# Moving row sums and a transposed copy from VectorE to ScalarE, and the V copy from ScalarE to VectorE, in a layer of attention and a quantised projection with two layer norms

## The chip, the cores and the metric

The kernel runs on all 8 cores of one Trainium2 chip, the same program on each. Two cores share a batch entry: each computes keys and values for all of its 4096 rows and the output for 2048 of them (four blocks of 512 rows, interleaved so that both cores have the same causal work). The metric is the device time of the slowest core in microseconds (us). TensorE is called PE below, VectorE DVE, ScalarE ACT, GpSimd POOL and SyncE SP, as in the profile.

## The reference

```python
def _layernorm(x, axis=-1, eps=1e-5):
    m = jnp.mean(x, axis=axis, keepdims=True)
    v = jnp.var(x, axis=axis, keepdims=True)
    return (x - m) / jnp.sqrt(v + eps)
# x: (4, 4096, 1024), 16 heads of 64, W_qkv: (3072, 1024), W_o: (1024, 1024)
def _L0_attn_ref(x, W_qkv, W_o):
    qkv = jnp.einsum('bsi,oi->bso', x, W_qkv)
    Q, K, V = jnp.split(qkv, 3, axis=-1)
    ...
    Q, K = (apply_rope(Q), apply_rope(K))
    scores = jnp.einsum('bhqd,bhkd->bhqk', Q, K) / jnp.sqrt(jnp.float32(d_k))
    scores = jnp.where(causal, scores, -jnp.inf)
    attn = jax.nn.softmax(scores, axis=-1)
    out = jnp.einsum('bhqk,bhkd->bhqd', attn, V)
    ...
    return jnp.einsum('bsi,oi->bso', out, W_o)
def _L0_ffn_ref(x, ternary_weight, bias, act_scale):
    scale = jnp.maximum(act_scale, 1e-05)
    x_int = jnp.clip(jnp.round(x / scale), -QB, QB)     # QB = 127
    x_dq = jnp.nan_to_num(x_int * scale, nan=0.0, posinf=10000.0, neginf=-10000.0)
    w = ternary_weight.astype(jnp.float32) - 1.0
    return jnp.einsum('bsi,oi->bso', x_dq, w) + bias
x = _layernorm(x + _L0_attn_ref(x, W_qkv, W_o), axis=-1)
x = _layernorm(x + _L0_ffn_ref(x, ternary_weight, bias, act_scale), axis=-1)
```

## The kernel before, in words

All work is issued through `Sched` (L30). Each step names its engine ("T" is PE, "V" DVE, "SC" ACT, "G" POOL, "SY" SP), what it reads and what it writes. The scheduler derives semaphore waits from these names and does not reorder: each engine runs its steps in the order in which the code adds them. A step that waits thus holds up all later steps of its engine.

There are three phases, with a barrier between them.

**Projections** (to about 620 us). Weights are turned by transposing DMAs, then 12 blocks of 512 rows of x are processed: 8 for keys and values, 4 for queries. A K block (`emit_proc`) runs over eight head pairs p. For each pair, `emit_rope_proj` multiplies on PE into pA or pB (L312, 8 matmuls), ACT copies the result to kraw (L318), PE swaps halves (L320) and ACT copies that to ksw (L324). `emit_rope_tail` then rotates on DVE: t2b (L333), t1b (L336) and krot (L339), and SP stores krot to k_scr (L391). There is one krot buffer, so the next krot waits until that store has landed; kraw and ksw have two buffers each. The tail of a pair is added one pair later. After each odd p, `emit_vproj` projects V for 128 rows: 16 matmuls into pC (L364), a copy of pC into v_stg (L374, on ACT), and a store to v_scr by SP (L379). There is one pC and one v_stg. Beside this PE transposes the next block's x (L293), which ACT copies to x_T (L298), and POOL loads the x after that (L283).

**Attention** (to about 1461 us). For 32 pairs of a block of 512 queries and a head pair: scores on PE, Exp on ACT, masks on DVE, and the product with V on PE. The change doesn't touch it.

**Output** (from about 1463 us). 16 groups of 128 rows pass through 16 stages each (`emit_stage`); group g enters stage 0 four steps after group g-1. In a step, the older groups' stages are added first. So one period of four steps holds all 16 stages, those of four different groups. Four sets of buffers are used in turn (`bi`), and `mst` holds 16 columns of row statistics per set. The stages:

- 0: PE's first product, with w_o (L612, 16 matmuls). 1: DVE adds x and gives y1f (L621).
- 2: DVE sums the rows of y1f (L625), ACT sums the squares (L628, a Square with accumulation over the row, its elementwise result going to the unused buffer sqb). 3: three tiny DVE operations give mean and variance (L633 scales the sum by 1/D). 4: Ln and Exp on ACT (L647, L651) give the inverse deviation.
- 5: DVE normalises into ylnf (L661) and divides by the scale (L665). 6: ACT casts to int32 and back (L669, L671). 7: DVE rounds and clips in five operations (L674 to L688), giving xq_bf.
- 8: PE transposes xq_bf (L693, 8 of them, into pT), DVE copies pT to xq_T (L697). 9: PE's second product, with the ternary weights (L702, 16 matmuls) and the bias (L710, 2).
- 10: DVE adds the residual (L716). 11 to 14: the second layer norm in the same way (L721, L724; L729 and two more; L743, L747; L752, L757). 15: SP stores the result.

The accumulation of stage 2 has this form before the change:

```python
s.add("SC", (lambda bi, moff: lambda sc: sc.activation(
    sqb[bi % 2][:], y1f[bi][:], ACTF.Square, scale=1.0 / float(np.sqrt(D)),
    accum_out=mst[:, moff + 3:moff + 4]))(bi, moff), ...)
```

Of the kernel before, what the change touches and what calls it, by code (L numbers as in the profile page):

```python
# [9 lines left out]
ALU = mybir.AluOpType  # L10
ACTF = mybir.ActivationFunctionType
AX = mybir.AxisListType.X

B, S, D, H, DK = 4, 4096, 1024, 16, 64
# [100 lines left out]
def build_nc():  # L115
# [27 lines left out]
    with es:  # L143
# [30 lines left out]
        with contextlib.ExitStack() as ph:  # L174
# [23 lines left out]
            s = Sched(CH, KS)  # L198
# [7 lines left out]
                                                 op0=ALU.max), reads=["sc_sb"], writes=["sc_sb"])  # L206
            s.add("V", lambda v: v.reciprocal(sc_sb[0:1, 2:3], sc_sb[0:1, 1:2]),
                  reads=["sc_sb"], writes=["sc_sb"])
            s.add("V", lambda v: v.memset(onesb[:], 1.0), writes=["onesb"])
            s.add("V", lambda v: v.tensor_scalar(biasb[:], bias_row[:], sc_sb[0:1, 2:3], None,  # L210
                                                 op0=ALU.mult),
                  reads=["bias_row", "sc_sb"], writes=["biasb"])
            s.add("T", lambda t: t.matmul(pA[:, 0:512], ones_f[0:1, 0:128], bias_row[0:1, 0:512],
                                          start=True, stop=True, skip_group_check=True),
                  reads=["ones_f", "bias_row"], writes=["pA"])
# [3 lines left out]
                  reads=["ones_f", "bias_row"], writes=["pA"])  # L219
            s.add("T", lambda t: t.matmul(pB[:, 0:1], ones_f[0:1, 0:128], sc_sb[0:1, 1:2],  # L220
                                          start=True, stop=True, skip_group_check=True),
                  reads=["ones_f", "sc_sb"], writes=["pB"])
            s.add("T", lambda t: t.matmul(pB[:, 1:2], ones_f[0:1, 0:128], sc_sb[0:1, 2:3],
                                          start=True, stop=True, skip_group_check=True),
                  reads=["ones_f", "sc_sb"], writes=["pB"])
            s.add("V", lambda v: v.tensor_copy(bias_bc[:], pA[:, :]),
                  reads=["pA"], writes=["bias_bc"])
            s.add("V", lambda v: v.tensor_copy(sprime_bc[:], pB[:, 0:1]),
                  reads=["pB"], writes=["sprime_bc"])
            s.add("V", lambda v: v.tensor_copy(rs_bc[:], pB[:, 1:2]),  # L230
                  reads=["pB"], writes=["rs_bc"])
# [21 lines left out]
            for ji, (src, row, dst, dkey, blk, base, ot, is_t) in enumerate(wjobs):  # L253
# [4 lines left out]
                    writes=["w_sti"])  # L258
# [102 lines left out]
            def emit_vproj(t8, i4, bi):  # L361
                for ic in range(8):
# [10 lines left out]
                dstv = v_stg[:].rearrange("p (j e k) -> p j e k", j=8, e=2)[:, :, :, 0:64]  # L373
                s.add("SC", (lambda dstv, srcv: lambda sc: sc.copy(dstv, srcv))(  # L374
                    dstv, srcv), reads=["pC"], writes=["v_stg"])
# [177 lines left out]
        with contextlib.ExitStack() as ph:  # L553
# [46 lines left out]
            def emit_stage(g16, st):  # L600
# [23 lines left out]
                elif st == 2:  # L624
                    s.add("V", (lambda bi, moff: lambda v: v.reduce_sum(  # L625
                        mst[:, moff + 1:moff + 2], y1f[bi][:], axis=AX))(bi, moff),
                        reads=[f"y1f{bi}"], writes=[f"mst{bi}"])
                    s.add("SC", (lambda bi, moff: lambda sc: sc.activation(  # L628
# [3 lines left out]
                elif st == 3:  # L632
                    s.add("V", (lambda bi, moff: lambda v: v.tensor_scalar(  # L633
                        mst[:, moff + 2:moff + 3], mst[:, moff + 1:moff + 2], 1.0 / D, None,
                        op0=ALU.mult))(bi, moff),
                        reads=[f"mst{bi}"], writes=[f"mst{bi}"])
                    s.add("V", (lambda bi, moff: lambda v: v.scalar_tensor_tensor(
# [53 lines left out]
                elif st == 8:  # L691
                    for c in range(8):
# [3 lines left out]
                            reads=[f"xq_bf{bi}", "identb"], writes=["pT"])  # L696
                    s.add("V", (lambda bi: lambda v: v.tensor_copy(xq_T[bi][:], pT[:, :]))(bi),  # L697
                          reads=["pT"], writes=[f"xq_T{bi}"])
# [21 lines left out]
                elif st == 11:  # L720
                    s.add("V", (lambda bi, moff: lambda v: v.reduce_sum(  # L721
                        mst[:, moff + 9:moff + 10], y1f[bi][:], axis=AX))(bi, moff),
                        reads=[f"y1f{bi}"], writes=[f"mst{bi}"])
                    s.add("SC", (lambda bi, moff: lambda sc: sc.activation(  # L724
# [3 lines left out]
                elif st == 12:  # L728
                    s.add("V", (lambda bi, moff: lambda v: v.tensor_scalar(  # L729
                        mst[:, moff + 10:moff + 11], mst[:, moff + 9:moff + 10], 1.0 / D, None,  # L730
                        op0=ALU.mult))(bi, moff),
                        reads=[f"mst{bi}"], writes=[f"mst{bi}"])
                    s.add("V", (lambda bi, moff: lambda v: v.scalar_tensor_tensor(
# [134 lines left out]
```

How the kernel before makes its waits and increments, by code:

```python
            def body(eng):  # L90
                waited = {}
                for e2, n2 in barrier.items():
                    if e2 != name and n2 > 0:
                        eng.wait_ge(sem_of(e2).h, n2)
                        waited[e2] = n2
                for e, fn, waits, tagname in self.steps:
                    if e != name:
                        continue
                    for we, wn in waits:
                        if wn > waited.get(we, 0):
                            eng.wait_ge(sem_of(we).h, wn)
                            waited[we] = wn
                    ins = fn(eng)
                    c = sem_of(tagname)
                    ins.then_inc(c.h, c.step)
# [669 lines left out]
            @block.sync  # L775
            def _(sy):
                sy.wait_ge(KS["out"].h, KS["out"].n)
```

## Time and profile before

| what | value |
|---|---|
| median of 2 runs | 1794.66 us (1791.52 to 1797.79) |
| profiled execution | 1793.22 us |
| its slowest core (core 5), first to last instruction | 1791.6 us |
| its other cores | 1776.6 to 1788.3 us |
| busy of 1791.6 us, core 5 | PE 1144.9, ACT 957.7, DVE 612.6, POOL 30.6 |

Busy times are of one core over the whole span and mix the three phases, so they say little about any one of them. A trace lists for every instruction its start, its duration, and in brackets the idle time of its engine before it with what ended that idle time. The granted clock is that of PE as a share of 2.4 GHz: 1.00 is the upper level, 0.50 the lower one (1.2 GHz).

### The profile page before, as it was taken

How to read it: one execution, taken by the hardware profiler on the slowest of the kernel's cores; microseconds unless marked ns; L12 is line 12 of the kernel's file. 1: busy time of each engine (PE TensorE's matmuls, PEld its weight loads, DVE VectorE, ACT ScalarE, POOL GpSimd, SP SyncE). 2: the span in 40 equal slices, each digit the busy share in tenths (PEclk: the TensorE clock that was granted, in tenths of full speed). 3: DMA queues.
4: the chain of work that ended last, by engine and by line, in shares of the span. 5: the costliest groups of instructions: out<-in, count | busy, mean ns of one | idle time of the engine just before them, and what ended most of it. 6: DMA issues, size and time to landing. Idle time of an engine off the chain costs nothing.

```text
span 1791.6 us, 18422 instructions; the slowest of 8 cores (1776.6 to 1791.6 us)
## 1 busy us (share of the span) xinstructions
PE 1144.9 (64%) x5064; PEld 378.6 (21%) x5064; DVE 612.6 (34%) x1225; ACT 957.7 (53%) x1147; POOL 30.6 (2%) x55
## 2 busy tenths in 40 slices
PE   0001788888877536677778778788888864554453
PEld 0001333333333201111111111112212111222221
DVE  0002122222233325533333232321122227767765
ACT  0001344444444336688888888888888852222221
POOL 0001000000000000000000000000000000000000
PEclk9999999999999967899999999988999987677677
DMA  9993644555443262322241323332222010112111
GB/s 107 111 169 94 109 115 104 119 123 121 103 100 74 48 116 62 109 86 93 95 112 57 111 74 112 110 111 74 74 74 74 1 47 24 47 47 71 48 47 47
DMA packets 112819, 153.31 MB, mean 86 GB/s; under 512 B 38736, under 2 KB 93008, under 8 KB 108368
## 3 DMA queue, kind: packets, MB, share of 16 engines
q1 hardware_dynamic: 65536, 113.26, 20.5%
q0 software_dynamic: 13648, 30.48, 12.0%
q10 hardware_dynamic: 33536, 8.39, 2.8%
q8 instruction: 44, 0.72, 0.2%
q14 instruction: 55, 0.45, 0.1%
HBM read 132.26 MB, written 46.14 MB: 100 GB/s over the span
## 4 chain that ended last, share of the span: by engine, by line
PE 37%; ACT 22%; DVE 14%; issue 11%; DMA 9%; another core or an unknown queue 4%; ACTq 3%; DVEq 0%; POOL 0%; SPq 0%; POOLq 0%
ACT exp_b L484 16%; PE pAV L506 8%; PE pC L364 6%; DVE exp_b L495 5%; PE pSC L469 5%; PE pR L612 4%; PE pR L702 3%; PE pA L312 3%; PE pB L312 3%; ACT kraw L318 3%; ACT recb L515 2%; DMA w_kvT<-wqkv_bf 2%; DMA maskb<-masks 2%; DMA q_scr<-krot 2%
## 5 line engine op out<-in xcount | busy, mean ns | idle before, releaser
L484 ACT ACTIVATE exp_b<-pSC 128x1024 bf16<-128x1024 f32 x640 | 606.8, 1045 | 148.9 <-PE pSC L474 143.5
L506 PE MATMUL pAV<-exp_b,v_run 128*128 128x512 bf16 x1280 | 415.6, 410 | 97.1 <-DVE exp_b L495 96.3
L495 DVE TENSOR_TENSOR exp_b<-exp_b,maskb 128x512 bf16<-128x512 bf16 x512 | 211.3, 425 | 372.3 <-ACT exp_b L484 310.3
L469 PE MATMUL pSC<-q_run,k_run 64*128 64x512 bf16 x640 | 254.0, 405 | 116.3 <-ACT exp_b L484 102.0
L474 PE MATMUL pSC<-q_run,k_run 64*128 64x512 bf16 x640 | 258.8, 413 | 0.0
L469 PEld LDWEIGHTS pSC<-q_run,k_run 64*128 64x128 bf16 x640 | 57.6, 94 | 413.7 <-issue 413.7
L506 PEld LDWEIGHTS pAV<-exp_b,v_run 128*128 128x128 bf16 x1280 | 77.4, 98 | 280.3 <-issue 280.3
L364 PE MATMUL pC<-w_kvT,x_T 128*128 128x512 bf16 x512 | 117.4, 383 | 0.0
L693 PE MATMUL pT<-identb,xq_bf 128*128 128x128 bf16 x128 | 16.2, 306 | 150.2 <-DVE mst L633 141.9
L522 DVE TENSOR_TENSOR attn_n<-pAV,recb 64x512 bf16<-64x512 f32 x32 | 21.8, 683 | 212.4 <-ACT recb L518 211.1
L267 PE MATMUL pD<-identb,w_st 128*128 128x128 bf16 x32 | 4.0, 306 | 139.8 <-DVE w_st L261 139.8
L612 PE MATMUL pR<-w_oT,attn_n 128*128 128x512 bf16 x256 | 84.1, 502 | 7.1 <-issue 7.1
L339 DVE TENSOR_TENSOR krot<-t1b,t2b 128x512 bf16<-128x512 bf16 x96 | 40.8, 425 | 137.1 <-DMA k_scr<-krot 115.2
L333 DVE TENSOR_TENSOR t2b<-kraw,cs_b 128x512 bf16<-128x512 bf16 x96 | 40.8, 425 | 132.6 <-ACT kraw L318 126.7
L374 ACT CAST v_stg<-pC 128x1024 bf16<-128x1024 f32 x32 | 32.4, 1012 | 79.7 <-PE pC L364 64.9
L259 ACT ACT_TABLE_LOAD x1 | 1.3, 1283 | 132.4 <-DMA w_kvT<-wqkv_bf 132.4
L628 ACT ACTIVATE sqb<-y1f 128x1024 f32<-128x1024 f32 x16 | 16.9, 1056 | 93.8 <-DVE mst L625 93.8
L312 PE MATMUL pA<-x_T,w_kvT 128*128 128x512 bf16 x256 | 61.9, 385 | 1.3 <-ACT x_T L298 1.3
L702 PE MATMUL pR<-w_fT,xq_T 128*128 128x512 bf16 x256 | 61.2, 394 | 1.9 <-DVE mst L656 1.0
L364 PEld LDWEIGHTS pC<-w_kvT,x_T 128*128 128x128 bf16 x512 | 49.2, 99 | 54.1 <-issue 2.4
L312 PE MATMUL pB<-x_T,w_kvT 128*128 128x512 bf16 x256 | 60.4, 378 | 0.0
L474 PEld LDWEIGHTS pSC<-q_run,k_run 64*128 64x128 bf16 x640 | 57.6, 94 | 0.0
(103 smaller groups left out, 984.6 us busy)
## 6 DMA issues: line engine op xcount, KB each, us to landing
v_scr<-v_stg SPq DMA_DIRECT2D x32, 512.0 KB, 3.5
v_run<-v_scr SPq DMA_DIRECT2D x8, 2048.0 KB, 9.4
v_run<-v_scr SPq DMA_DIRECT2D x8, 1536.0 KB, 7.7
x_tm<-x_kv POOLq DMA_DIRECT2D x8, 1024.0 KB, 11.3
k_scr<-krot SPq DMA_DIRECT2D x64, 128.0 KB, 2.5
v_run<-v_scr SPq DMA_DIRECT2D x8, 1024.0 KB, 5.6
k_run<-k_scr SPq DMA_DIRECT2D x8, 1024.0 KB, 6.0
xo<-x_own SPq DMA_DIRECT2D x16, 512.0 KB, 4.2
```

Source lines behind the costliest of these rows:

```text
L312: s.add("T", (lambda pk, wT, p, ic, xb: lambda t: t.matmul(pk[:, 0:512], wT[:, ic * 2048 + p * 128: ic * 2048 + (p + 1) * 128] if wT is w_ ...
L318: s.add("SC", (lambda pk, kr: lambda sc: sc.copy(kr[:], pk[:, 0:512]))(pk, kr), reads=[pkkey], writes=[krk])
L333: s.add("V", (lambda cs, kr: lambda v: v.tensor_tensor(t2b[:], kr[:], cs[:, 0:512], ALU.mult))(cs, kr), reads=[krk, cskey], writes=["t2b"])
L339: s.add("V", lambda v: v.tensor_tensor(krot[:], t1b[:], t2b[:], ALU.add), reads=["t1b", "t2b"], writes=["krot"])
L364: s.add("T", (lambda i4, ic, half, b: lambda t: t.matmul(pC[:, half * 512:(half + 1) * 512], x_T[b][:, ic * 512 + i4 * 128: ic * 512 + (i4 ...
L469: s.add("T", (lambda sb_, bi, t: lambda te: te.matmul(pSC[sb_][:, 0:512], k_run[bi][0:64, t * 128:(t + 1) * 128], q_run[bi][0:64, :], star ...
L474: s.add("T", (lambda sb_, bi, t: lambda te: te.matmul(pSC[sb_][:, 512:1024], k_run[bi][64:128, t * 128:(t + 1) * 128], q_run[bi][64:128, : ...
L484: s.add("SC", (lambda eb, sb_: lambda sc: sc.activation(exp_b[eb][:, :], pSC[sb_][:, :], ACTF.Exp))(eb, sb_), reads=[f"pSC{sb_}"], writes= ...
L495: s.add("V", (lambda eb, moff, half: lambda v: v.tensor_tensor(exp_b[eb][:, half * 512:(half + 1) * 512], exp_b[eb][:, half * 512:(half + ...
L506: s.add("T", (lambda eb, bi, t, hh, n, pit: lambda te: te.matmul(pAV[pit][:, hh * 512:(hh + 1) * 512], v_run[bi][:, t * 256 + hh * 128: t ...
L612: s.add("T", (lambda sl, i4, dc, half, pw: lambda te: te.matmul(pR[pw][:, half * 512:(half + 1) * 512], attn_n[:, dc * 2048 + sl * 512 + i ...
L702: s.add("T", (lambda ic, half, bi, pf: lambda te: te.matmul(pR[pf][:, half * 512:(half + 1) * 512], xq_T[bi][:, ic * 128:(ic + 1) * 128], ...
```

## The change

Four steps change their engine.

- The V copy of the projections (L374) moves from ACT to DVE.
- The row sums of stages 2 and 11 (L625, L721), two reductions on DVE, become two Identity passes with accumulation on ACT, scaled by 1/D. They stand right ahead of the Square passes and write the mean directly.
- The scalings by 1/D on DVE (L633, L729) go.
- The copy of the transposed values in stage 8 (L697) moves from DVE to ACT.

In the new file lines behind stage 3 are numbered 3 lower, those behind stage 12 six lower.

```diff
@@ emit_vproj
-                s.add("SC", (lambda dstv, srcv: lambda sc: sc.copy(dstv, srcv))(
+                s.add("V", (lambda dstv, srcv: lambda v: v.tensor_copy(dstv, srcv))(
                     dstv, srcv), reads=["pC"], writes=["v_stg"])
@@ emit_stage
                 elif st == 2:
-                    s.add("V", (lambda bi, moff: lambda v: v.reduce_sum(
-                        mst[:, moff + 1:moff + 2], y1f[bi][:], axis=AX))(bi, moff),
-                        reads=[f"y1f{bi}"], writes=[f"mst{bi}"])
+                    s.add("SC", (lambda bi, moff: lambda sc: sc.activation(
+                        sqb[bi % 2][:], y1f[bi][:], ACTF.Identity, scale=1.0 / D,
+                        accum_out=mst[:, moff + 2:moff + 3]))(bi, moff),
+                        reads=[f"y1f{bi}"], writes=["sqb", f"mst{bi}"])
                     s.add("SC", (lambda bi, moff: lambda sc: sc.activation(
                         sqb[bi % 2][:], y1f[bi][:], ACTF.Square, scale=1.0 / float(np.sqrt(D)),
...
                 elif st == 3:
-                    s.add("V", (lambda bi, moff: lambda v: v.tensor_scalar(
-                        mst[:, moff + 2:moff + 3], mst[:, moff + 1:moff + 2], 1.0 / D, None,
-                        op0=ALU.mult))(bi, moff),
-                        reads=[f"mst{bi}"], writes=[f"mst{bi}"])
...
                             reads=[f"xq_bf{bi}", "identb"], writes=["pT"])
-                    s.add("V", (lambda bi: lambda v: v.tensor_copy(xq_T[bi][:], pT[:, :]))(bi),
+                    s.add("SC", (lambda bi: lambda sc: sc.copy(xq_T[bi][:], pT[:, :]))(bi),
                           reads=["pT"], writes=[f"xq_T{bi}"])
...
                 elif st == 11:
-                    s.add("V", (lambda bi, moff: lambda v: v.reduce_sum(
-                        mst[:, moff + 9:moff + 10], y1f[bi][:], axis=AX))(bi, moff),
-                        reads=[f"y1f{bi}"], writes=[f"mst{bi}"])
+                    s.add("SC", (lambda bi, moff: lambda sc: sc.activation(
+                        sqb[bi % 2][:], y1f[bi][:], ACTF.Identity, scale=1.0 / D,
+                        accum_out=mst[:, moff + 10:moff + 11]))(bi, moff),
+                        reads=[f"y1f{bi}"], writes=["sqb", f"mst{bi}"])
...
                 elif st == 12:
-                    s.add("V", (lambda bi, moff: lambda v: v.tensor_scalar(
-                        mst[:, moff + 10:moff + 11], mst[:, moff + 9:moff + 10], 1.0 / D, None,
-                        op0=ALU.mult))(bi, moff),
-                        reads=[f"mst{bi}"], writes=[f"mst{bi}"])
```

DVE's queue in the output phase, before, from the add of stage 10 of one group to the first tiny operations behind the rounding (vch, sch, tch are the semaphores of DVE, ACT and PE):

```order
L716 SCALAR_TENSOR_TENSOR y1f<-pR,sprime_bc,ylnf 128x1024 [waits tch]
L625 TENSOR_REDUCE mst<-y1f 128x1
L721 TENSOR_REDUCE mst<-y1f 128x1 [waits vch]
L674 TENSOR_TENSOR rdl<-uf 128x1024 [waits sch]
L677 SCALAR_TENSOR_TENSOR uf<-rdl,uf 128x1024 [waits vch]
L681 TENSOR_SCALAR rdl<-rdl 128x1024 [waits vch]
L685 TENSOR_TENSOR uf<-uf,rdl 128x1024 [waits vch]
L688 TENSOR_SCALAR xq_bf<-uf 128x1024 [waits vch]
L633 TENSOR_SCALAR mst<-mst 128x1 [waits sch]
```

The same place after the change, where L713 is the former L716, and L671 to L685 are the former L674 to L688:

```order
L713 SCALAR_TENSOR_TENSOR y1f<-pR,sprime_bc,ylnf 128x1024 [waits tch]
L671 TENSOR_TENSOR rdl<-uf 128x1024 [waits sch]
L674 SCALAR_TENSOR_TENSOR uf<-rdl,uf 128x1024 [waits vch]
L678 TENSOR_SCALAR rdl<-rdl 128x1024 [waits vch]
L682 TENSOR_TENSOR uf<-uf,rdl 128x1024 [waits vch]
L685 TENSOR_SCALAR xq_bf<-uf 128x1024 [waits vch]
L634 SCALAR_TENSOR_TENSOR mst<-mst 128x1 [waits sch]
```

The two reductions between the residual add and the rounding are gone, and so is the scaling behind it.

ACT's queue over one period of the output phase, before:

```order
L647 ACTIVATE mst<-mst 128x1 [waits vch]
L651 ACTIVATE mst<-mst 128x1 [waits sch]
L743 ACTIVATE mst<-mst 128x1 [waits vch]
L747 ACTIVATE mst<-mst 128x1 [waits sch]
L669 CAST ui<-uf 128x1024 [waits vch]
L671 CAST uf<-ui 128x1024 [waits sch]
L628 ACTIVATE sqb,mst<-y1f 128x1024 [waits vch]
L724 ACTIVATE sqb,mst<-y1f 128x1024 [waits sch,vch]
```

And after:

```order
L694 COPY xq_T<-pT 128x1024 [waits tch]
L644 ACTIVATE mst<-mst 128x1 [waits vch]
L648 ACTIVATE mst<-mst 128x1 [waits sch]
L737 ACTIVATE mst<-mst 128x1 [waits vch]
L741 ACTIVATE mst<-mst 128x1 [waits sch]
L666 CAST ui<-uf 128x1024 [waits vch]
L668 CAST uf<-ui 128x1024 [waits sch]
L625 ACTIVATE sqb,mst<-y1f 128x1024 [waits vch]
L629 ACTIVATE sqb,mst<-y1f 128x1024 [waits sch]
L718 ACTIVATE sqb,mst<-y1f 128x1024 [waits sch,vch]
L722 ACTIVATE sqb,mst<-y1f 128x1024 [waits sch]
```

The copy of the transposed values now stands ahead of Ln and Exp, and each Square has an Identity pass ahead of it.

DVE's queue in a K block after the change (before it, the same rows stand there without the two of L374):

```order
L374 CAST v_stg<-pC 128x16x64 [waits ks_v_scr,tch]
L333 TENSOR_TENSOR t2b<-kraw,cs_b 128x512 [waits sch,vch]
L336 TENSOR_TENSOR t1b<-ksw,cs_b 128x512 [waits sch]
L339 TENSOR_TENSOR krot<-t1b,t2b 128x512 [waits ks_k_scr,vch]
L333 TENSOR_TENSOR t2b<-kraw,cs_b 128x512 [waits sch,vch]
L336 TENSOR_TENSOR t1b<-ksw,cs_b 128x512 [waits sch]
L339 TENSOR_TENSOR krot<-t1b,t2b 128x512 [waits ks_k_scr,vch]
L374 CAST v_stg<-pC 128x16x64 [waits ks_v_scr,tch]
```

The V copy, which waits for PE, now has the rotation of the pair just projected behind it and a krot that waits for a store ahead of it.

## Rows read from the trace of the kernel before

**Rows 1.** The page's first line and the slowest core's span and clock

```profile
span 1791.6 us, 18422 instructions; the slowest of 8 cores (1776.6 to 1791.6 us)
...
core 5: 1791.6 us, clock 0.904
```

**Rows 2.** Busy time by stretch: stretch, length, PE, PEld, DVE, ACT, POOL, clock, DMA, GB/s

```profile
330.00:410.00 80.00, 65.97 (x343) 29.71 (x342) 20.65 (x50) 35.28 (x50) 3.61 (x6) 1.00 0.49 113
1580.00:1620.00 40.00, 21.11 (x84) 8.99 (x84) 28.39 (x43) 10.40 (x20) 0.00 (x0) 0.71 0.16 53
```

**Rows 3.** The chain of waits, output phase: start, us, what

```profile
1508.18 4.37 PE pR L612 x16
1512.55 3.45 PE pR L702 x16
...
1526.73 5.32 PE pR L612 x16
...
1546.24 5.80 PE pR L612 x16
...
1566.23 4.36 PE pR L612 x16
```

**Rows 4.** Timeline, one period of the output phase: start, us, engine, line, operation

```profile
1594.18 1.28 DVE L716 SCALAR_TENSOR_TENSOR y1f<-pR,sprime_bc,ylnf 128x1024 f32<-128x1024 f32 x1 [1.72 <-PE pR L710]
1595.38 1.21 DVE L625 TENSOR_REDUCE mst<-y1f 128x1 f32<-128x1024 f32 x1
...
1597.64 1.21 DVE L674 TENSOR_TENSOR rdl<-uf 128x1024 f32<-128x1024 f32 x1
...
1603.26 1.01 PE L693 MATMUL pT<-identb,xq_bf 128*128 128x128 bf16 x8 [9.19 <-DVE mst L633]
...
1604.76 0.69 DVE L697 COPY xq_T<-pT 128x1024 bf16<-128x1024 bf16 x1 [0.30 <-PE pR L612]
...
1606.60 0.75 DVE L665 TENSOR_SCALAR uf<-ylnf,rs_bc 128x1024 f32<-128x1024 f32 x1
...
1610.18 1.23 DVE L621 TENSOR_TENSOR y1f<-pR,xo 128x1024 f32<-128x1024 f32 x1 [2.83 <-PE pR L612]
...
1614.17 1.28 DVE L716 SCALAR_TENSOR_TENSOR y1f<-pR,sprime_bc,ylnf 128x1024 f32<-128x1024 f32 x1 [1.72 <-PE pR L710]
```

**Rows 5.** Groups by line: busy us, mean ns of one, idle before

```profile
L298 ACT COPY x_T<-pD 128x1024 bf16<-128x1024 bf16 x24 | 24.4, 1016 | 10.0 <-PE pD L293 9.8
...
L628 ACT ACTIVATE sqb<-y1f 128x1024 f32<-128x1024 f32 x16 | 16.9, 1056 | 93.8 <-DVE mst L625 93.8
...
L697 DVE COPY xq_T<-pT 128x1024 bf16<-128x1024 bf16 x16 | 11.1, 692 | 1.5 <-PE pT L693 0.9 <-PE pR L612 0.6
...
L651 ACT ACTIVATE mst<-mst 128x1 f32<-128x1 f32 x16 | 3.2, 203 | 1.5
L628 ACT ACTIVATION_READ_ACCUMULATOR sqb<-y1f 128x1 f32 x16 | 3.0, 186 | 0.0
...
L628 ACT ACT_TABLE_LOAD x1 | 1.3, 1283 | 13.3 <-DVE mst L625 13.3
```

**Rows 6.** Busy time by stretch, clock third from the end, where PE is idle

```profile
1598.00:1599.00 1.00, 0.00 (x0) 0.00 (x0) 0.89 (x2) 1.00 (x2) 0.00 (x0) 0.82 0.00 0
1599.00:1600.00 1.00, 0.00 (x0) 0.00 (x0) 1.00 (x1) 0.13 (x2) 0.00 (x0) 0.50 0.00 0
```

**Rows 7.** Timeline, projections: the V copy, and one slow store

```profile
382.75 1.01 ACT L374 CAST v_stg<-pC 128x1024 bf16<-128x1024 f32 x1 [2.35 <-PE pC L364]
...
384.53 0.59 ACT L318 CAST kraw<-pA 128x512 bf16<-128x512 f32 x1 [0.77 <-PE pA L312]
...
388.90 3.62 PE L364 MATMUL pC<-w_kvT,x_T 128*128 128x512 bf16 x16
...
442.73 0.42 DVE L339 TENSOR_TENSOR krot<-t1b,t2b 128x512 bf16<-128x512 bf16 x1 [6.53 <-DMA k_scr<-krot]
...
448.06 3.62 PE L364 MATMUL pC<-w_kvT,x_T 128*128 128x512 bf16 x16
```

## The prediction

> **What bounds the kernel now.** I read the page's head and the cores first, then the busy time by stretch, then the chain of waits, and last the timeline of one repeating unit in each stretch that the change touches. The slowest core spans 1791.6 us of an execution that took 1793.22 us, so 1.6 us lie outside the span [rows 1]. [Rows 2] show two of the three phases, with different limits: in the projections (330 to 410 us) PE is busy 66 of 80 us, ACT 35 and DVE 21; in the output phase (from 1463 us on) DVE is busy 28.4 of 40 us, PE 21.1 and ACT 10.4. The attention phase between them is not edited.
>
> The output phase repeats once per group of 128 rows. In the chain, the first product of four successive groups starts at 1508.18, 1526.73, 1546.24 and 1566.23 [rows 3]: 58.05 us for three groups, 19.35 us each. [Rows 4] are one such period. The reader should see a ring that passes between DVE and PE. DVE's L716 (1594.18) is followed by the two reductions (L625 at 1595.38, L721 behind it) and by the rounding group, L674 at 1597.64 up to L688. When that ends PE can start the eight transposes (L693, 1603.26), 9.19 us after its last matmul. Behind them PE runs the next group's first product (L612), then the second one (L702); DVE waits 2.83 us for the first (L621) and 1.72 us for the second (L716, 1614.17), and the ring is closed. So DVE is in the ring from L716 to L688, PE from the transposes to the second product, and whatever else DVE and ACT do must only fit beside PE's part.
>
> **The reductions (stages 2 and 11).** Both leave DVE. They stand between L716 and L674, on the ring. L674 began 2.26 us after L625 (1597.64 - 1595.38), and L625 began 1.20 us after L716. L674 reads nothing of L716, so it can take L625's place and the ring loses 2.26 us. Which L674 gain? Those of groups 1 to 14 have both reductions ahead, 14 x 2.26 = 31.6 us. That of group 15 has one, half of it, 1.1. That of group 0 had its input only when the reduction beside it was ending, so it gains nothing.
>
> **Their replacement on ACT.** Each becomes an Identity pass with accumulation, priced as the Square beside it: 1.056 plus 0.186 us for reading the accumulator, some 1.29 us from one to the next [rows 5]. ACT then does per group four such passes (5.2), the transposed copy (1.0), two casts (2.1) and four tiny ones (0.8): 9.1 us. The ring is then 19.35 - 2.26 = 17.1 us, so ACT stays half idle. Lateness: the passes of stage 2 start after L621, those of stage 11 after L716. The latter end 1.28 + 2 x 1.29 = 3.9 us after L716's start, and DVE reads their results only after L688, which lies more than 6 us behind L716. Hidden. If that cover were gone, each pass would cost 1.29 us a period. The two scalings by 1/D (0.15 us each) lay beside the transposes and save nothing, except on the chains of the first and the last group, where no other group is beside them: 0.4 us together.
>
> **The transposed copy (stage 8).** DVE's copy takes 0.692 us. ACT's same form (L298, 128x1024 bf16 out of PSUM) takes 1.016 [rows 5]. It is queued on ACT ahead of Ln and Exp of stage 4, for which DVE's stage 5 (L656, L661, L665) waits. Counted from the transposes' start T: the copy started at T+1.50 (1604.76). On ACT it ends at T+2.5, Ln and Exp (0.203 each, 0.3 apart) at T+3.1, and stage 5 at about T+5.2, where L665 ended at T+4.1 (1607.35). L621 behind it began at T+6.92, and in the period with the shortest first product (4.37 instead of 5.80) would at about T+5.5. So the copy's detour still ends 0.3 to 1.7 us before PE does. Cost in the ring 0; without that cover, up to 1.1 us a period. Only for groups 14 and 15 is there no first product to hide it: 2 x 0.33 = 0.7 us lost.
>
> A rule of the Trainium skill speaks against both moves (ScalarE: Activation LUTs, Rules for kernel authors: elementwise work belongs on VectorE, which is up to about three times faster in bf16). The rows agree in direction, 1.016 against 0.692. If such lengths decided, the kernel would lose 16 x 0.33 = 5 us on the copies; by the ring above they are hidden, and a busy engine is relieved.
>
> **The clock in the ring.** Transposes and the start of the first product run at the lower level (1.2 of 2.4 GHz): of the idle time before them the granted clock was 0.82 in 1598 to 1599 us and 0.50 in the next, 4.6 us after the last matmul [rows 6]. The idle time will be 9.19 - 2.26 = 6.9 us, still longer, so I expect the same fall. How long the low level lasts differs: the first product takes 4.37, 5.32 or 5.80 us, 5.16 in the mean. I take this mean again. The bounds, if every group got the shortest or the longest, are 15 x (5.16 - 4.37) = 12 us less and 15 x 0.64 = 10 us more; a mix lies between.
>
> **The V copy (L374).** 32 copies move from ACT to DVE. Nothing is gained on ACT: there it ran from 382.75 to 383.76, and the next operation (L318 at 384.53) waited for PE anyway [rows 7]. On DVE this shape isn't shown; the nearest row is L716 (128x1024 f32 out of PSUM), 1.28 us. I take that, 0.27 more than on ACT. What counts is DVE's order: the copy stands behind the rotation of pair p-1 and ahead of that of pair p. It holds up this rotation until pC is complete, and its store to k_scr is issued about 1 us later than before (before it was held on SP behind v_scr's store instead). PE writes pC again at 388.90, 6.15 us after the copy's start at 382.75, and the copy takes 1.3. The critical place is the slow store, once per block of 512 rows: krot (442.73) had waited 6.53 us for k_scr. There are nine such waits between 203 and 521 us, of 5 to 8 us; this one stands for them. With the store 1 us later, krot ends at 444.1, the copy at 445.4, and pC is wanted at 448.06 [rows 7]. It just fits. Bounds: -1 us (some of ACT's delays at these places go) and +9 us (each of nine slow stores passes its 1 us on to PE). I take +1, near the lower end, since the rows leave 2.6 us of room.
>
> **Sum.** -31.6 - 1.1 - 0.4 + 0.7 + 1 = -31.4 us. From the profiled 1793.2 this gives 1761.8 us. That execution stands 1.4 us under the median of 1794.66, well inside its runs (1791.52 to 1797.79). The forecast is 1762 us, 1.8% faster. A change of 2%, about what a measurement of this kernel can tell, would need 1758.8 us, so the forecast falls just short of it.
>
> **Rivals.**
> 1. The clock never falls. With PE idle for 2.3 us less, the first product could run at 2.4 GHz throughout, as the second does (3.45 us for its 16 matmuls [rows 3], against a mean of 5.16). That takes a further 1.7 us from each of 15 periods: 1762 - 25 = 1737 us. Against it: the fall came 4.6 us after the last matmul, and 6.9 remain.
> 2. The wait moves to ACT. If ACT's copy, Ln and Exp come a microsecond later than I count, L621 is late in the ring by about 1 us, and half of the gain is given back: 1762 + 15 = 1777 us. For it: only 0.3 us of room in the shortest period.
> 3. Slower than before: DVE's queue in the projections. The V copy waits behind a krot that waits for a store; if the late copy delays pC, PE loses this time, the next store too is late, and the delays pile up. It decides from the point where the copy ends more than 2.6 us later than counted. In the extreme each of nine slow waits (6.53) plus the copy (1.28) lies bare: 70 us, so 1832 us; from 3.5 us at each of nine on, the kernel is slower than before. Against it: DVE has 21 of 80 us of work there.
> 4. Table loads. The output phase has one (1.28 us [rows 5]) although Square, Ln, Exp and casts alternate in it; if Identity were in another set than Square, four per period would add 5.1 us, ACT 14.3 of 17.1, nearly all hidden: 1765 us. The Trainium skill (ScalarE: Activation LUTs, What ACT_TABLE_LOAD costs) gives about 2.66 us for a switch with its drain; by that ACT would have 19.7 us per period and the gain would be gone, 1800 us. The same page (Table sets) says that cheap functions such as identity are in every set, with which the single load agrees.
>
> **Chances.** The sum 0.79, of which 0.25 below 1758.8 (by the clock's phase), rival 1 0.04, rival 2 0.11, rival 3 0.04, rival 4 0.02. Faster by over 2%: 0.25 + 0.04 = 0.29. Slower by over 2%: most of rival 3, 0.03. Within: 0.68. Range for 8 in 10: 1750 (the clock's better bound) to 1775 (its worse bound with a few us of V copies, and most of rival 2).
>
> **What would show it.** Right: first products of successive groups start some 17.1 us apart; L671 (before L674) starts about 1.2 us after L713 (before L716); DVE still waits for PE at L621, with over 0.3 us; PE's idle time before the transposes is near 6.9 us and the clock in it falls to 0.50; one table load; PE's rhythm in the projections as before, with the V copy on DVE starting right behind pC's last matmul. Wrong: DVE's L653 late behind ACT's Exp with no wait left at L621 (rival 2), more than one table load (rival 4), or gaps before pC's matmuls with DVE waiting for k_scr, and a later end of the projections (rival 3).

## The result, and the profile after

The changed kernel takes 1754.37 us in the median (1747.25 to 1786.53, 11 runs), against 1797.47 us before (10 runs). The ratio is 0.9771, with a 95% interval of 0.9749 to 0.9793: 2.3% faster, some 41 us. The ratio and its interval leave out executions in which the cores of one die ran at a lower clock. The forecast was 1762 us and 31 us less; the range held, but the gain is a third larger than the sum said. The profiled execution took 1757.99 us, 35.2 us less than the profiled one before (1793.22), so the pair of traces read below shows less than the 41 us.

First the page's head and the busy time by stretch, the same two stretches as [rows 2] (columns: stretch, length, PE, PEld, DVE, ACT, POOL, clock, DMA share, GB/s).

```profile
span 1756.4 us, 18404 instructions; the slowest of 8 cores (1733.7 to 1756.4 us)
```

```profile
330.00:410.00 80.00, 65.59 (x346) 29.82 (x347) 28.82 (x57) 26.61 (x42) 3.61 (x6) 1.00 0.49 112
1580.00:1620.00 40.00, 20.27 (x84) 8.88 (x84) 27.03 (x38) 18.91 (x34) 0.00 (x0) 0.81 0.21 69
```

In the projections DVE has taken 8 us of work from ACT and PE is as busy as before. In the output phase ACT does nearly twice as much as before, 18.9 us of 40 against 10.4. More is done there in 40 us, since the period is shorter. The chain of waits shows that, with the same columns as [rows 3]:

```profile
1484.12 5.68 PE pR L612 x16
...
1501.74 5.41 PE pR L612 x16
...
1519.08 5.27 PE pR L612 x16
...
1587.61 5.14 PE pR L612 x16
1592.75 3.45 PE pR L699 x16
...
1604.69 5.14 PE pR L612 x16
...
1621.76 5.14 PE pR L612 x16
...
1638.82 5.14 PE pR L612 x16
```

The last four groups shown start 17.08, 17.07 and 17.06 us apart, where [rows 3] had 18.55, 19.51 and 19.99. The first product takes 5.14 us in each of them, where it took 4.37, 5.32 or 5.80. It comes to this value from above: the first three groups shown have 5.68, 5.41 and 5.27 us and start 17.62 and 17.34 us apart. One period in the timeline, to be laid beside [rows 4]:

```profile
1604.78 1.01 ACT L694 COPY xq_T<-pT 128x1024 bf16<-128x1024 bf16 x1 [4.17 <-PE pT L690]
1605.69 0.21 ACT L644 ACTIVATE mst<-mst 128x1 f32<-128x1 f32 x1
...
1607.53 0.75 DVE L662 TENSOR_SCALAR uf<-ylnf,rs_bc 128x1024 f32<-128x1024 f32 x1
...
1609.93 1.23 DVE L621 TENSOR_TENSOR y1f<-pR,xo 128x1024 f32<-128x1024 f32 x1 [1.64 <-PE pR L612]
...
1611.25 1.06 ACT L625 ACTIVATE sqb<-y1f 128x1024 f32<-128x1024 f32 x1 [0.70 <-DVE y1f L621]
...
1613.92 1.28 DVE L713 SCALAR_TENSOR_TENSOR y1f<-pR,sprime_bc,ylnf 128x1024 f32<-128x1024 f32 x1 [1.72 <-PE pR L707]
1615.12 1.22 DVE L671 TENSOR_TENSOR rdl<-uf 128x1024 f32<-128x1024 f32 x1
...
1617.50 0.19 ACT L722 ACTIVATION_READ_ACCUMULATOR sqb<-y1f 128x1 f32 x1
...
1620.74 1.01 PE L690 MATMUL pT<-identb,xq_bf 128*128 128x128 bf16 x8 [6.94 <-DVE mst L634]
```

The reader should see four things. L671 starts 1.20 us after L713, in the place that the first reduction had. ACT's two pairs of passes begin behind L621 and L713 and are over at 1617.7, some 3 us before DVE's tiny operations use their results (from L634 at 1620.52 on). The copy's detour ends with L662 at 1608.3, and DVE then still waits 1.64 us for PE (L621). PE's idle time before the transposes is 6.94 us, where it was 9.19. The clock in it, again by stretches:

```profile
1617.00:1618.00 1.00, 0.00 (x0) 0.00 (x0) 0.89 (x2) 0.69 (x2) 0.00 (x0) 1.00 0.00 0
1618.00:1619.00 1.00, 0.00 (x0) 0.00 (x0) 0.90 (x2) 0.00 (x0) 0.00 (x0) 0.60 0.00 0
1619.00:1620.00 1.00, 0.00 (x0) 0.00 (x0) 0.89 (x2) 0.00 (x0) 0.00 (x0) 0.50 0.00 0
```

It falls to the lower level 4.4 us after the last matmul, as it did 4.6 us after it in [rows 6], so the shorter idle time does not prevent the fall. The groups by line give DVE's new copy, ACT's new passes and copy, and the one table load of the output phase:

```profile
L374 DVE CAST v_stg<-pC 128x1024 bf16<-128x1024 f32 x32 | 39.2, 1224 | 90.2 <-PE pC L364 90.1
...
L625 ACT ACTIVATE sqb<-y1f 128x1024 f32<-128x1024 f32 x16 | 17.0, 1059 | 10.3 <-DVE y1f L621 10.2
...
L694 ACT COPY xq_T<-pT 128x1024 bf16<-128x1024 bf16 x16 | 16.2, 1013 | 67.4 <-PE pT L690 67.4
...
L625 ACT ACT_TABLE_LOAD x1 | 1.3, 1283 | 11.4 <-DVE y1f L621 11.4
```

**Where the time went.** I cut each core's execution at four instructions: the first L318, the mask load (L446), the first masked step (L495) and the first output product (L612). The table has the means over the 8 cores of one profiled execution each, in us. "Attention" is from the first L495 to the first L612, "output" from there to the end. Within one execution the cores differ by some us, most in the attention phase.

| kernel | L318 to mask load | attention | output | ratio of times, 95% interval |
|---|---|---|---|---|
| before | 426.4 | 807.6 | 327.9 | |
| the change | 427.0 | 804.7 | 295.0 | 0.9771, 0.9749 to 0.9793 |
| e1 V copy alone | 427.1 | 804.7 | 328.5 | 0.9962, 0.9937 to 0.9987 |
| e2 row sums alone | 426.4 | 810.4 | 295.0 | 0.9812, 0.9781 to 0.9844 |
| e3 transposed copy alone | 426.6 | 809.4 | 328.6 | 1.0015, 0.9991 to 1.0040 |
| e4 change without V copy | 425.3 | 806.7 | 294.5 | 0.9834, 0.9800 to 0.9868 |
| e5 rounding first | 428.1 | 803.3 | 265.8 | 0.9603, 0.9578 to 0.9628 |
| e6 Identity twice | 425.7 | 803.8 | 296.5 | 0.9776, 0.9736 to 0.9815 |
| e7 e4 + tiny DVE steps | 427.7 | 809.3 | 294.4 | 0.9779, 0.9751 to 0.9806 |
| e8 change + tiny ACT steps | 431.7 | 809.2 | 296.6 | 0.9789, 0.9732 to 0.9847 |
| r_after the change again | 427.2 | 804.0 | 294.9 | 0.9762, 0.9725 to 0.9799 |
| r_no_v e4 again | 428.0 | 808.8 | 294.9 | 0.9814, 0.9771 to 0.9856 |
| r_tiny_act e8 again | 427.1 | 806.3 | 294.8 | 0.9790, 0.9748 to 0.9832 |
| e9 new order | 427.9 | 804.9 | 264.3 | 0.9604, 0.9544 to 0.9663 |

The output phase lost 32.9 us, where the terms of the sum for it gave 32.4. The projections changed by 0.6 us. The attention phase, whose code is the same, was 2.9 us shorter in the mean, which with the output phase is about the 35.2 us of this pair. What is left of the 41 us lies outside this pair of executions: in the attention phase of others, or in which core happens to be the slowest.

### The profile page after: what moved, and what is told of

It is laid out like the page before. It is cut to its first block, busy times and chain, and to the rows that moved or that the text cites. A ratio compares the mean times of both kernels' runs of the same rounds, so it can differ in the third digit from the quotient of the medians.

```text
span 1756.4 us, 18404 instructions; the slowest of 8 cores (1733.7 to 1756.4 us)
## 1 busy us (share of the span) xinstructions
PE 1147.5 (65%) x5064; PEld 379.2 (22%) x5064; DVE 596.8 (34%) x1177; ACT 974.5 (55%) x1195; POOL 30.6 (2%) x55
## 4 chain that ended last, share of the span: by engine, by line
PE 39%; ACT 22%; DVE 12%; issue 11%; DMA 9%; another core or an unknown queue 4%; ACTq 3%; DVEq 0%; POOL 0%; SPq 0%; POOLq 0%
ACT exp_b L484 15%; PE pAV L506 9%; PE pC L364 6%; DVE exp_b L495 5%; PE pSC L469 5%; PE pR L612 4%; PE pA L312 3%; PE pR L699 3%; PE pB L312 3%; ACT kraw L318 3%; DMA w_kvT<-wqkv_bf 2%; DMA q_scr<-krot 2%; ACT recb L515 2%; DMA maskb<-masks 2%
## 5 line engine op out<-in xcount | busy, mean ns | idle before, releaser
L495 DVE TENSOR_TENSOR exp_b<-exp_b,maskb 128x512 bf16<-128x512 bf16 x512 | 211.7, 425 | 365.3 <-ACT exp_b L484 306.2
L318 ACT CAST kraw<-pA 128x512 bf16<-128x512 f32 x48 | 28.1, 586 | 153.3 <-PE pA L312 144.8
L612 PE MATMUL pR<-w_oT,attn_n 128*128 128x512 bf16 x256 | 84.2, 502 | 7.1 <-issue 7.1
L339 DVE TENSOR_TENSOR krot<-t1b,t2b 128x512 bf16<-128x512 bf16 x96 | 40.8, 425 | 122.4 <-DMA k_scr<-krot 98.3
L374 DVE CAST v_stg<-pC 128x1024 bf16<-128x1024 f32 x32 | 39.2, 1224 | 90.2 <-PE pC L364 90.1
L318 ACT CAST kraw<-pB 128x512 bf16<-128x512 f32 x48 | 28.1, 586 | 56.7 <-PE pB L312 42.7
```

The source lines that it names most:

```text
L318: s.add("SC", (lambda pk, kr: lambda sc: sc.copy(kr[:], pk[:, 0:512]))(pk, kr), reads=[pkkey], writes=[krk])
L339: s.add("V", lambda v: v.tensor_tensor(krot[:], t1b[:], t2b[:], ALU.add), reads=["t1b", "t2b"], writes=["krot"])
L374: s.add("V", (lambda dstv, srcv: lambda v: v.tensor_copy(dstv, srcv))(dstv, srcv), reads=["pC"], writes=["v_stg"])
L495: s.add("V", (lambda eb, moff, half: lambda v: v.tensor_tensor(exp_b[eb][:, half * 512:(half + 1) * 512], exp_b[eb][:, half * 512:(half + ...
L612: s.add("T", (lambda sl, i4, dc, half, pw: lambda te: te.matmul(pR[pw][:, half * 512:(half + 1) * 512], attn_n[:, dc * 2048 + sl * 512 + i ...
```

## The experiments

**Each part alone.** Three kernels do one part of the change each, and a fourth leaves the V copy out.

e1_v_only, from the kernel before:

```diff
-                s.add("SC", (lambda dstv, srcv: lambda sc: sc.copy(dstv, srcv))(
+                s.add("V", (lambda dstv, srcv: lambda v: v.tensor_copy(dstv, srcv))(
                     dstv, srcv), reads=["pC"], writes=["v_stg"])
```

> Only the V copy moves to VectorE. Theory A (the prediction's ring: all of the gain is in the output phase, the V copy is hidden): ratio 0.999 to 1.002, projections from the first krot to the mask load 424 us as before, give or take 2. Rival B (the gain beyond the output phase's 33 us comes from the V copy): ratio 0.993 to 0.996, that is 7 to 12 us less, seen in the projections or at the start of the attention phase.

Measured: 1785.89 us against 1790.67, ratio 0.9962. The projections are as long as before (427.1), the output phase too, and the attention phase is 2.9 us shorter than in the kernel before in the mean of the cores, and 6.0 us on the core where it is longest (809.1 against 815.1). So rival B's size holds roughly (0.993 to 0.996 was said, and the interval is 0.9937 to 0.9987), and theory A's range, from 0.999 on, lies just outside the interval. By the traces the place is the attention phase and not the projections.

e2_sums_only, which is the change with both copies back where they were (shown against the kernel before):

```diff
                 elif st == 2:
-                    s.add("V", ... v.reduce_sum(mst[:, moff + 1:moff + 2], y1f[bi][:], axis=AX) ...
+                    s.add("SC", ... sc.activation(sqb[bi % 2][:], y1f[bi][:], ACTF.Identity,
+                        scale=1.0 / D, accum_out=mst[:, moff + 2:moff + 3]) ...
```

(and the same in stage 11, without the two scalings)

> Only the row sums become Identity passes; both copies stay where they were. A: the output phase alone shrinks, from 328 to about 295 us, so 33 us, ratio 0.981 to 0.983. B (V copy brings the rest): the same 0.981 to 0.983 here, while the whole change has 0.977. C (the sums alone bring the whole 41 us, by something outside the ring): ratio 0.975 to 0.979.

Measured: 1758.63 us, ratio 0.9812; the output phase takes 295.0 us. A and B both hold here. C's range (0.975 to 0.979) meets the interval (0.9781 to 0.9844) only at its end, so the sums alone hardly bring the 41 us; e4 below speaks more clearly against C.

e3_copy_only, from the kernel before:

```diff
-                    s.add("V", (lambda bi: lambda v: v.tensor_copy(xq_T[bi][:], pT[:, :]))(bi),
+                    s.add("SC", (lambda bi: lambda sc: sc.copy(xq_T[bi][:], pT[:, :]))(bi),
                           reads=["pT"], writes=[f"xq_T{bi}"])
```

> Only the copy of the transposed values moves to ScalarE. A: hidden in the ring but for the last two groups, +0.7 us: ratio 0.999 to 1.002, output phase 328 to 329 us. Rival (the copy's 0.69 us on VectorE was part of the ring): 16 x 0.69 = 11 us less, ratio 0.994.

Measured: ratio 1.0015 (0.9991 to 1.0040), output phase 328.6 us against 327.9. The copy is hidden and costs the 0.7 us that the last two groups were to pay. Its groups by line, from 1470 to 1750 us:

```profile
L621 DVE TENSOR_TENSOR y1f<-pR,xo 128x1024 f32<-128x1024 f32 x15 | 18.4, 1224 | 23.5 <-PE pR L612 20.9 <-PE pR L702 2.7
...
L697 ACT COPY xq_T<-pT 128x1024 bf16<-128x1024 bf16 x14 | 14.2, 1012 | 73.5 <-PE pT L693 73.5
```

DVE still waits for PE at L621, 23.5 us in 15 times. In the kernel before it was 43.4 us, of which 9 were the first group's, which this window leaves out. The copy has used up slack and nothing else.

e4_no_v is the change with L374 back on ScalarE.

> The whole change with the V copy back on ScalarE. A: output phase 295 us as with the whole change, ratio 0.981 to 0.983. B: the same, and 7 to 12 us behind the whole change. C: ratio 0.975 to 0.979, like the whole change.

Measured: 1758.74 us, ratio 0.9834, output phase 294.5. C's range lies outside the interval (0.9800 to 0.9868). The V copy is worth something here too, the difference to the whole change (0.9749 to 0.9793) being 0.0063, though from two comparisons.

**Is the ring what closes the period?** e5_round_first, from the changed kernel:

```diff
             for k in range(NSTAGE + OFF * 15 + 1):
-                for g16 in range(16):
-                    st = k - OFF * g16
-                    if 0 <= st < NSTAGE:
-                        emit_stage(g16, st)
+                todo = [(g16, k - OFF * g16) for g16 in range(16)
+                        if 0 <= k - OFF * g16 < NSTAGE]
+                if k % 4 == 2:
+                    todo = [(g16, st) for g16, st in todo if st != 10]
+                elif k % 4 == 3:
+                    late = [(g16, 10) for g16, st in todo if st == 11]
+                    rank = {15: 0, 7: 1, 10: 2, 11: 3, 3: 4}
+                    todo = sorted(todo + late, key=lambda e: rank[e[1]])
+                for g16, st in todo:
+                    emit_stage(g16, st)
```

> The whole change, and in the output phase the rounding of stage 7 is put ahead of stage 10's residual add in VectorE's queue (it reads nothing of it; stage 10 then runs just ahead of stage 11). A (the ring is closed by queue order on VectorE, not by data): the wait for the second product leaves the ring, the period falls from 17.1 to about 14.3 us, the output phase from 295 to 255 to 262 us, ratio 0.955 to 0.960. Rival (the period is set by PE with its low clock, or by data from stage 10): output phase stays at 290 to 295 us, ratio 0.977.

Measured: 1722.02 us, ratio 0.9603, output phase 265.8 us. The second product is out of the ring and 29 us go. That is less than the 33 to 40 that A gave (255 to 262 us were expected), but the rival (290 to 295) falls. So the ring was closed by DVE's queue order. The timeline of its slowest core says where the missing microseconds are:

```profile
1566.64 1.01 PE L690 MATMUL pT<-identb,xq_bf 128*128 128x128 bf16 x8 [5.21 <-DVE xq_bf L685]
...
1569.99 0.19 ACT L722 ACTIVATION_READ_ACCUMULATOR sqb<-y1f 128x1 f32 x1
1570.08 0.99 ACT L694 COPY xq_T<-pT 128x1024 bf16<-128x1024 bf16 x1
...
1571.58 0.21 DVE L653 TENSOR_SCALAR mst<-mst 128x1 f32<-128x1 f32 x1 [0.82 <-ACT mst L737]
...
1575.95 1.23 DVE L671 TENSOR_TENSOR rdl<-uf 128x1024 f32<-128x1024 f32 x1
```

The transposed copy (L694) now stands behind the passes of stage 11 on ACT and starts 3.44 us after the transposes, where it started 1.1 us after them in the changed kernel. Ln, Exp and stage 5 follow late, and L671 of the next rounding with them. ACT has become part of the ring.

**Are the Identity passes hidden?** e6_double_identity does each of them twice:

```diff
+                    s.add("SC", (lambda bi, moff: lambda sc: sc.activation(
+                        sqb[bi % 2][:], y1f[bi][:], ACTF.Identity, scale=1.0 / D,
+                        accum_out=mst[:, moff + 2:moff + 3]))(bi, moff),
+                        reads=[f"y1f{bi}"], writes=["sqb", f"mst{bi}"])
```

(in stage 11 likewise)

> The whole change with every Identity pass done twice (32 more passes of 1.25 us on ScalarE). A (the passes are hidden beside the ring; ScalarE 11.7 of 17.1 us): output phase 295 to 298 us, only the ends of the first and last group grow by 1.3 us each, ratio 0.977 to 0.980. Rival (ScalarE is now in the ring, so passes cost): one or two passes per period more, output phase 315 to 335 us.

Measured: output phase 296.5 us, ratio 0.9776. 32 further passes, 40 us of ACT's time, cost 1.5 us, no more than the 1.3 us at each end that were expected. The passes are hidden.

**What is it in the V copy's move?** Two kernels were to tell whether it is the work or the number of instructions ahead of the attention phase. e7_tiny_dve is the change with the V copy on ScalarE and, behind it:

```diff
+                s.add("V", lambda v: v.memset(dum[:, 3:4], 1.0), writes=["dumw"])
```

> The whole change with the V copy back on ScalarE, and a one-column memset on VectorE where the moved copy stood, so that VectorE's instruction stream is as long as with the whole change. Asks whence the 4 us come that the attention phase is shorter with the V copy on VectorE. D (it is the length of VectorE's stream): attention phase (first masked step to first output product) 805 us in the mean of the cores, no pass of the last block at 37.5 us, ratio 0.977. E (it is the length of ScalarE's stream, or the place of the copy's work itself): 808 to 810 us with some cores at 37.5 us a pass, ratio 0.981 to 0.983.

Measured: attention 809.3 us, as with any other kernel that has the V copy on ScalarE, but a ratio of 0.9779. The trace speaks for E, the time for D (the interval, 0.9751 to 0.9806, leaves out E's range). Two of its 8 cores had three passes at 37.5 us in a row, the other six had one such pass (what a pass is follows below).

e8_tiny_act is the change with one more memset that fills `dum` and, behind the V copy:

```diff
+                s.add("SC", lambda sc: sc.copy(dum[:, 2:3], dum[:, 0:1]),
+                      reads=["dumv"], writes=["dums"])
```

> The whole change, and a one-column copy on ScalarE where the V copy stood, so that ScalarE's instruction stream is as long as before. E1 (the length of ScalarE's stream decides): attention phase 808 to 810 us in the mean of the cores with some cores at 37.5 us a pass, ratio 0.981 to 0.983. E2 (the copy's work and place decide, or VectorE's stream): 805 us, ratio 0.977.

Measured: attention 809.2 us (E1), ratio 0.9789 with an interval from 0.9732 to 0.9847, which holds E1 and E2. The profiled execution is the odd one: two of its cores lost 20 us in the projections, and it took 1773.99 us, where the other four took 1750.1 to 1750.6. The width of the interval is its doing, and the four others speak for E2. In the trace no core had 37.5 us passes in a row; four had a single one of 37.8. So three kernels were compared again on one chip.

> The whole change once more, on the same chip as the next two, to compare the three with each other. Attention phase 804 to 805 us in the mean of the cores, none with 37.5 us passes; ratio 0.975 to 0.979.

> The whole change with the V copy on ScalarE, again. If the V copy's move is worth what it seemed (some 0.5%): attention phase 807 to 810 us, some cores with 37.5 us passes, ratio 0.981 to 0.985. If that was the luck of one chip: same as the whole change within 0.002.

> The whole change plus a one-column copy on ScalarE per V copy, again (in its first run the trace and the times pointed different ways). If the number of ScalarE instructions ahead of the attention phase is what moved it: attention 808 to 810 us, ratio 0.981 to 0.985 as without the V copy's move. If the work or place of the V copy is: 804 to 805 us, 0.975 to 0.979.

Measured: 1749.59 us (0.9762) for the change, 1760.88 (0.9814) with the V copy on ScalarE, 1754.42 (0.9790) with the tiny ScalarE steps. Attention took 804.0, 808.8 and 806.3 us. The three ratios share one set of executions of the kernel before, so the three are better compared with each other: the executions behind the ratios have the means 1750.0, 1759.3 and 1754.3 us. The move of the V copy is worth 9.3 us (standard error 1.8), or 0.5%, here also, and that was not one chip's luck. The tiny steps lie 4.3 us above the change and 5.0 us below the kernel with the V copy on ScalarE (standard errors 1.7 and 2.0), so they seem to take back about half of it. Neither expectation said that: whether the number of ScalarE's instructions is the cause stays open. One core of r_after had two 37.5 us passes, where none was expected.

What differs in the attention phase can be seen. In the last block each of the eight head pairs is one pass, here cut from one L515 (ACT's Ln at the end of a pair) to the next. The busy time by stretch of three such passes in the kernel before, on its core 4, and of a later one there:

```profile
1200.00:1237.54 37.54, 31.15 (x126) 7.50 (x128) 7.98 (x18) 32.31 (x35) 0.00 (x0) 0.91 0.26 89
1237.54:1275.08 37.54, 31.25 (x127) 7.42 (x128) 7.99 (x18) 32.30 (x35) 0.00 (x0) 0.91 0.27 88
1275.08:1312.62 37.54, 31.30 (x127) 7.42 (x128) 7.98 (x18) 32.31 (x34) 0.00 (x0) 0.91 0.26 87
1350.44:1385.65 35.21, 28.97 (x127) 7.47 (x128) 7.98 (x18) 31.83 (x35) 0.00 (x0) 1.00 0.08 33
```

And in the changed kernel, on core 5:

```profile
1209.70:1244.90 35.20, 29.28 (x129) 7.48 (x128) 7.98 (x18) 31.82 (x35) 0.00 (x0) 1.00 0.25 94
1244.90:1281.28 36.38, 30.46 (x129) 7.37 (x128) 7.99 (x18) 32.15 (x35) 0.00 (x0) 0.95 0.24 90
1281.28:1316.48 35.20, 29.28 (x129) 7.47 (x128) 7.98 (x18) 31.83 (x34) 0.00 (x0) 1.00 0.26 95
1316.48:1352.86 36.38, 30.46 (x129) 7.36 (x128) 7.98 (x18) 32.15 (x34) 0.00 (x0) 0.95 0.25 90
```

The same work takes 35.2 us where PE keeps the upper level, 36.4 at a mean clock of 0.95 and 37.5 at 0.91. Most cores keep to one of two patterns over most of the block: 37.5 again and again, or 35.2 and 36.4 in turn, which is 1.7 us less per pass. The share of the DMA engines doesn't tell them apart: it is 0.26 in the slow passes above and 0.25 in the changed kernel's fast ones. With the V copy on ScalarE and no further steps (before, e2, e3, e4, r_no_v), 14 of 40 cores had 37.5 us passes, with it on VectorE (the change, e1, e5, e6, e9, r_after) 1 of 48, each kernel in one profiled execution. Among the 40, the 14 have attention phases of 810.5 to 817.8 us (mean 814.8) and the 26 others 800.8 to 810.1 (mean 805.3), so this pattern goes with most of the difference. The mean attention phase is 808.6 against 804.2 us, and the longest 817.8 against 809.7. As the slowest core makes the time, the difference of the longest ones, 8 us, is the nearer to the 0.5% measured.

**A better version.** e9_reorder, from the changed kernel:

```diff
-            for k in range(NSTAGE + OFF * 15 + 1):
-                for g16 in range(16):
-                    st = k - OFF * g16
-                    if 0 <= st < NSTAGE:
-                        emit_stage(g16, st)
+            ORDER = [(8, 2), (4, 1), (10, 3), (0, 0), (9, 2), (11, 3), (5, 1), (6, 1),
+                     (12, 3), (13, 3), (1, 0), (2, 0), (7, 1), (14, 3), (15, 3), (3, 0)]
+            for n16 in range(16 + 3):
+                for st, back in ORDER:
+                    if 0 <= n16 - back < 16:
+                        emit_stage(n16 - back, st)
```

> The whole change, and the sixteen stages of the output phase in an order of their own: on VectorE 3, 10, 5, 12, 1, 7, 14 and on ScalarE 8, 4, 11, 6, 13, 2, so that neither the rounding nor the copy and Ln/Exp stand behind another group's second norm. Ring theory: the ring is transposes, copy, Ln and Exp, stage 5, casts, rounding, about 14 us, with stage 1's wait for PE inside it; output phase 245 to 258 us against 266 with the rounding alone first; ratio 0.950 to 0.957. Rival (PE, whose first product now waits for stage 10 and keeps the low clock, closes the ring): 262 to 270 us, ratio 0.960.

Measured: output phase 264.3 us, ratio 0.9604: the rival. (The ratio's interval, 0.9544 to 0.9663, holds both; the output phase decides.) Its waits from 1500 to 1700 us on the slowest core, longest first (engine, line, what it waited for: us, times, longest):

```profile
PE pT L690 <- DVE mst L746: 37.5, 13, 2.9
DVE y1f L621 <- PE pR L612: 35.0, 12, 3.6
...
PE pR L612 <- DVE mst L653: 17.5, 8, 2.4
```

and the timeline of one of its periods:

```profile
1580.13 0.61 PE L690 MATMUL pT<-identb,xq_bf 128*128 128x128 bf16 x8 [2.89 <-DVE mst L746]
...
1581.36 1.28 DVE L713 SCALAR_TENSOR_TENSOR y1f<-pR,sprime_bc,ylnf 128x1024 f32<-128x1024 f32 x1
...
1583.17 5.99 PE L612 MATMUL pR<-w_oT,attn_n 128*128 128x512 bf16 x15 [2.43 <-DVE mst L653]
...
1588.99 3.62 PE L699 MATMUL pR<-w_fT,xq_T 128*128 128x512 bf16 x16
1589.26 1.22 DVE L621 TENSOR_TENSOR y1f<-pR,xo 128x1024 f32<-128x1024 f32 x1 [3.56 <-PE pR L612]
```

The first product starts 3.0 us after the transposes instead of 0.8, as it must wait until stage 10 has read the buffer that it writes, and DVE waits 3.56 us for it at L621. PE's first product is in the ring again, behind DVE's rounding and stage 10's add. Both orders beat the kernel before and the changed one, by 4.0% and some 1.7%; e5 is the simpler of the two and its interval is the narrower.

## Why the prediction was right or wrong

**In the whole.** The measured 1754.37 us lies in the range of 1750 to 1775, but in the part below 1758.8, to which the prediction gave 0.25, and for another reason: it had the clock's phase in the output phase in mind there, and the further gain came outside the output phase. That the range held is in part luck. "Faster by over 2%" had 0.29.

**The reductions: right.** The sum had 14 x 2.26 + 1.1 us. The period fell from 19.35 to 17.07 us, by 2.28, and L671 took L625's place to the hundredth. With the two scalings and the last two copies the output phase was to lose 32.4 us and lost 32.9; e2 shows that the sums do it alone (295.0 us).

**Their replacement on ACT: right.** The passes take 1.059 us, priced at 1.056; from one to the next it is 1.24 us (1611.25 to 1612.49 in the trace), priced at 1.29. And e6 shows that a second set costs 1.5 us in all.

**The transposed copy: right.** Predicted +0.7 us and nothing in the ring; e3 measured +0.7 in the output phase. The detour ended 4.6 us after the transposes' start, where 5.2 was counted, and L621 waited a further 1.64. The Trainium skill's rule that simple elementwise work belongs on VectorE (ScalarE: Activation LUTs, Rules for kernel authors) agrees with the single copy, 1.013 against 0.692 us, and says nothing on the kernel's time, as the ring decides.

**The clock in the ring: right in the mean, by assumption.** The first product settled at 5.14 us, from 5.68 at first, instead of going round in three lengths with the mean 5.16. I had taken the mean for want of better; that it settled at one value was not foreseen, and that this value is so near to the mean is luck.

**The V copy: not contradicted in the projections, wrong in the whole.** It was to cost 1 us and the projections grew by 0.6, both in the pair before and after and in the mean of the six kernels with the copy on VectorE (425.7 to 428.1 us) against the five without (425.3 to 428.0); that is within their spread. The copy took 1.224 us where 1.28 was taken. DVE waited less for k_scr than before (98.3 us against 115.2), so the slow store did no harm. The step that failed is the sentence that the attention phase is not edited, which I took for: has no term in the sum. The runs put a term of -7 to -11 us on the move of the V copy: e1 against before (0.0038 of 1791 us), e4 against the change (0.0063) and r_no_v against r_after (0.0052). With 9 us of it and the projections' 0.6 taken apart, the sum is -32.4 + 0.6 - 9 = -41 us, as measured. That is no proof of its own, since the 9 us come from whole times too. The traces show the attention phase 4.4 us shorter in the mean and 8 us at its longest; they put the term there, with its size between these.

**Rivals.** 1 fell: the clock still goes down 4.4 us after the last matmul. 2 fell for the change (1.64 us of wait left at L621), and came up in e5, where ACT's copy does start late. 3 fell: the projections grew by 0.6 us, as above. 4 fell: one table load in the output phase, at the Identity pass that comes first. The single load agrees with the Trainium skill (ScalarE: Activation LUTs, Table sets: cheap functions are part of every set).

**What stays open.** Why the attention phase falls less often into the slower pattern when the V copy is not on ScalarE. The work, the number of instructions ahead of the phase on either engine, and the moment at which it begins all differ. By the attention phase, e8 and r_tiny_act (809.2 and 806.3 us) lie nearer to the kernels with the copy on ScalarE than the change does, and e7 (809.3) with them. By the times, e7 and four of e8's five executions are as fast as the change, and r_tiny_act lies halfway. How the slower pattern comes about was not tested either.

## What to carry to other kernels

In a software pipeline over in-order queues, follow one period round: an instruction that stands between two others on the path costs its full time even where no data binds it, and one beside a wait costs nothing. Here 33 us went when two reductions left such a place, and a further 29 us when only the order of two stages was changed. Look for such an order before moving work between engines, and after each step ask which engine closes the ring next; e9 shows it going back to PE.

## What the runs showed of the hardware

Phases with identical code and waits inside them took different times in different cores of one execution: 801.9 to 815.1 us for the attention phase before, with the clock's mean from 0.94 down to 0.92. The pattern of clock and work repeats itself from pass to pass (37.5 us four times over, or 35.2 and 36.4 in turn), and in the output phase of the changed kernel it settled, over some seven periods, from 17.62 to 17.07 us with 5.14 us for the first product, where it had gone round in three lengths before. The attention phase moved by 0.5% in the mean (808.6 against 804.2 us) between builds that differ only outside it, which is as much as a small edit brings: the output phase and the attention phase had to be compared apart to see either.
